# Self-loops of a graph convolution: products with the identity, or ones on the diagonal

## What was changed

In `build_and_convolve` GpSimd adds the 125x125 identity in place to the diagonal tile of each block of `adj`, one turn after the block was built, and a new semaphore `looped` counts these additions. TensorE waits for `looped` where it waited for ScalarE's copies. The two products with the identity for each block are gone from the first convolution and from the second. In `general`, which does not act here, VectorE writes the identity to the diagonal tiles at its end.

```diff
@@ build_and_convolve, semaphores
+        looped = sem("looped")
@@ build_and_convolve, order of the turns, for all engines
             turn(0, 0, build=True)
-            turn(1, 1, build=True)
-            turn(2, 0, build=True, convolve=True)
-            turn(3, 1, build=True, convolve=True, scale=True)
+            turn(1, 1, build=True, loops=True)
+            turn(2, 0, build=True, loops=True, convolve=True)
+            turn(3, 1, build=True, loops=True, convolve=True, scale=True)
             with eng.Fori(1, NB // 4) as r:
                 for k in range(4):
-                    turn(4 * r + k, k % 2, build=True, convolve=True, scale=True, split=True)
-            turn(NB - 1, 0, build=True, convolve=True, scale=True, split=True)
-            turn(NB, 1, convolve=True, scale=True, split=True)
+                    turn(4 * r + k, k % 2, build=True, loops=True, convolve=True, scale=True, split=True)
+            turn(NB - 1, 0, build=True, loops=True, convolve=True, scale=True, split=True)
+            turn(NB, 1, loops=True, convolve=True, scale=True, split=True)
             turn(NB + 1, 0, convolve=True, scale=True, split=True)
@@ build_and_convolve, GpSimd
                         pool.tensor_tensor(blk(s.h2[:, :, HID:2 * HID], t - 4), z[:, odd], blk(s.h2[:, :, 0:HID], t - 4),
                                            ALU.subtract).then_inc(lo_r, 1)
+                    if loops:
+
+                        pool.wait_ge(copied, (t + 1) * NCH)
+                        own = s.adj[0:BL, bass.ds((t - 1) * (N + BL), BL)]
+                        pool.tensor_tensor(own, own, s.ident16[0:BL, 0:BL], ALU.add).then_inc(looped, 1)
 
                 turns(pool, turn)
+                pool.wait_ge(looped, NB)
                 pool.wait_ge(lo_r, NB + 2)
@@ build_and_convolve, TensorE
                         if convolve and c == 2:
                             pe.wait_ge(fold.m_r, 1)
-                            pe.wait_ge(copied, t * NCH)
+                            pe.wait_ge(looped, t - 1)
                             pe.wait_ge(biased, t - 1)
                         if convolve:
                             while h * (NCH - 2) < (c - 1) * NB:
                                 for p in range(2):
-                                    pe.matmul(dst, s.adj[0:BL, bass.ds((t - 2) * N + h * BL, BL)],
-                                              s.h1[:, h, p * HID:(p + 1) * HID], start=(h == 0 and p == 0), stop=False,
-                                              skip_group_check=True)
+                                    mm = pe.matmul(dst, s.adj[0:BL, bass.ds((t - 2) * N + h * BL, BL)],
+                                                   s.h1[:, h, p * HID:(p + 1) * HID], start=(h == 0 and p == 0),
+                                                   stop=(h == NB - 1 and p == 1), skip_group_check=True)
                                 h += 1
                     if convolve:
-
-                        for p in range(2):
-                            mm = pe.matmul(dst, s.ident16[0:BL, 0:BL], blk(s.h1[:, :, p * HID:(p + 1) * HID], t - 2),
-                                           start=False, stop=(p == 1), skip_group_check=True)
                         mm.then_inc(conv, 1)
@@ convolve_and_slice, TensorE
-                steps = 2 * (NB + n)
+                steps = 2 * NB
                 for x in range(q * steps // of, (q + 1) * steps // of):
                     h, p = divmod(x, 2)
-                    if h < NB:
-                        mm = pe.matmul(bank(s, CV[c % 2], 128, 0, n * BL), s.h2[:, h, p * HID:(p + 1) * HID],
-                                       adj[:, c * CHUNK:c * CHUNK + n, h, :], start=(x == 0), stop=False, skip_group_check=True)
-                    else:
-                        k = h - NB
-                        mm = pe.matmul(bank(s, CV[c % 2], 128, k * BL, BL), s.h2[:, c * CHUNK + k, p * HID:(p + 1) * HID],
-                                       s.ident16[0:BL, 0:BL], start=False, stop=(x == steps - 1), skip_group_check=True)
+                    mm = pe.matmul(bank(s, CV[c % 2], 128, 0, n * BL), s.h2[:, h, p * HID:(p + 1) * HID],
+                                   adj[:, c * CHUNK:c * CHUNK + n, h, :], start=(x == 0), stop=(x == steps - 1),
+                                   skip_group_check=True)
```

More of the change, by code:

```diff
@@ L988, in _, with turn @@
                 start_at(dve, [biased], 1)
-                def turn(t, odd, build=False, convolve=False, scale=False, split=False):
+                def turn(t, odd, build=False, loops=False, convolve=False, scale=False, split=False):
                     for g in range(GROUPS):
@@ L1242, in _ @@
                         link(dve.memset(s.arena, 0.0))
+                        for b in range(NB):
+                            link(dve.tensor_copy(s.adj[0:BL, b * (N + BL):b * (N + BL) + BL], s.ident16[0:BL, 0:BL]))
             dve.end_ifs()
```

## The program it belongs to

```python
def _gcn_norm(edge_index, num_nodes):
    src, dst = (edge_index[0], edge_index[1])
    loop = jnp.arange(num_nodes, dtype=src.dtype)
    src = jnp.concatenate([src, loop])          # every node has an edge to itself
    dst = jnp.concatenate([dst, loop])
    deg = jax.ops.segment_sum(jnp.ones_like(dst, dtype=jnp.float32), dst, num_segments=num_nodes)
    deg_inv_sqrt = jnp.where(deg > 0, jax.lax.rsqrt(deg), 0.0)
    norm = deg_inv_sqrt[src] * deg_inv_sqrt[dst]
    return (src, dst, norm)

def _gcn_conv(x, W, b, src, dst, norm, num_nodes):
    h = x @ W                                   # 3125 x 128, then 3125 x 256
    msgs = h[src] * norm[:, None]
    return jax.ops.segment_sum(msgs, dst, num_segments=num_nodes) + b

h = jax.nn.relu(_gcn_conv(xn, W1, b1, src, dst, norm, n))
gnn = _gcn_conv(h, W2, b2, src, dst, norm, n)
x = x + gnn + mix(xn)
x = x + ffn(_layernorm(x))
```

## Where the time went without the edit

| | |
|---|---|
| time, median of 3 runs | 556.28 us (550.23 to 556.91) |
| profiled execution, own time | 557.97 us |
| its span, granted TensorE clock | 556.1 us, 0.941 |
| PE busy | 483.4 us (87%) |
| DVE busy | 362.5 us (65%) |
| ACT busy | 243.3 us (44%) |
| POOL busy | 240.9 us (43%) |

### Profiler output for the unedited kernel

The page is one execution under the profiler, slowest core; times in us unless marked ns, Lnnn a source line. Parts: engine busy times, 40 slices in busy tenths (PEclk is TensorE's granted clock), DMA queues, the critical chain, the costliest instruction groups (busy, mean ns, idle before and its releaser), DMA issues. The chain is left out here.

```text
span 556.1 us, 12048 instructions
## 1 busy us (share of the span) xinstructions
PE 483.4 (87%) x4046; PEld 352.4 (63%) x4046; DVE 362.5 (65%) x714; ACT 243.3 (44%) x513; POOL 240.9 (43%) x313
## 2 busy tenths in 40 slices
PE   2679799987999999999499899999999886686996
PEld 1235476666999999998246455655555553353996
DVE  5355657767888888883015878788877999336332
ACT  3235636544877777775001343344344444401000
POOL 4588576540021111111004666666665776482000
PEclk9969889997999999999699999999999998966799
DMA  5623112102000000000321114110111100000132
GB/s 140 151 63 106 53 56 66 47 28 3 3 2 1 0 0 0 0 0 2 116 63 46 35 38 119 37 37 28 30 38 39 46 1 1 5 7 1 46 100 86
DMA packets 25495, 22.79 MB, mean 41 GB/s; under 512 B 6242, under 2 KB 24587, under 8 KB 25324
## 3 DMA queue, kind: packets, MB, share of 16 engines
q1 hardware_dynamic: 21242, 18.07, 12.0%
q10 hardware_dynamic: 3250, 3.20, 1.9%
q0 software_dynamic: 960, 0.96, 0.8%
HBM read 15.81 MB, written 6.41 MB: 40 GB/s over the span
## 5 line engine op out<-in xcount | busy, mean ns | idle before, releaser
L1045 ACT ACTIVATE adj<-PS 125x500 f32 (+3 forms) x175 | 90.7, 566 | 25.8 <-PE PS L1077 23.8
L1088 PE MATMUL PS<-h_parts,adj 125*125 125x128 f16 x1250 | 94.1, 223 | 1.3 <-DVE yz L1005 1.2
L1522 PE MATMUL PS<-adj,h_parts 125*128 125x500 f16 (+1 forms) x350 | 82.8, 362 | 7.3 <-PEq L157 7.3
L1088 PEld LDWEIGHTS PS<-h_parts,adj 125*125 (+1 forms) x1250 | 83.5, 137 | 2.6 <-issue 1.6
L1021 POOL TENSOR_TENSOR h_parts<-yz,h_parts 125x128 f32 (+1 forms) x25 | 21.5, 860 | 120.8 <-ACT h_parts L1053 120.8
L777 PE MATMUL PS<-adj 128*125 128x512 f32 x100 | 55.5, 682 | 8.3 <-ACT adj L660 8.3
L1077 PE MATMUL PS<-agg_rows 128*125 128x125 f16 x625 | 60.2, 230 | 1.5 <-issue 1.4
L998 DVE TENSOR_TENSOR agg_rows<-iotaW,loT 128x750 f16<-128x750 f16 x100 | 57.5, 575 | 3.4 <-DVEq L73 2.7
L1522 PEld LDWEIGHTS PS<-adj,h_parts 125*128 125x128 f16 x350 | 32.9, 99 | 41.0 <-issue 11.2
L998 DVE TENSOR_TENSOR agg_rows<-iotaW,keyT 128x750 f16<-128x750 f16 x100 | 57.5, 575 | 0.0
L408 POOL TENSOR_TENSOR adj<-adj,minus_half 125x9 f32<-125x9 f32 (+2 forms) x30 | 47.5, 1585 | 20.0 <-DVE adj L505 12.2
(11 more groups left out here) (215 smaller groups left out, 841.6 us busy)
## 6 DMA issues: line engine op xcount, KB each, us to landing
adj<-in_x SPq DMA_DIRECT2D x50, 125.0 KB
xnT_spill<-adj SPq DMA_DIRECT2D x25, 125.0 KB, 2.3
out<-adj ACTq DMA_DIRECT2D x25, 125.0 KB
agg_rows<-dinv_spill SPq DMA_DIRECT2D x1, 1562.5 KB
keyT<-xnT_spill SPq DMA_DIRECT2D x9, 125.0 KB, 2.1
loT<-xnT_spill SPq DMA_DIRECT2D x8, 125.0 KB, 2.1
adj<-xnT_spill SPq DMA_DIRECT2D x8, 125.0 KB, 2.0
adj<-in_wkvT SPq DMA_DIRECT2D x1, 512.0 KB, 5.2
```

Source lines behind the costliest of these rows:

```text
L1045: act.activation(dst, src, ACT.Copy).then_inc(copied, 1)
L1088: pe.matmul(dst, s.adj[0:BL, bass.ds((t - 2) * N + h * BL, BL)], s.h1[:, h, p * HID:(p + 1) * HID], start=(h == 0 and p == 0), stop=False, ...
L1522: mm = pe.matmul(bank(s, CV[c % 2], 128, 0, n * BL), s.h2[:, h, p * HID:(p + 1) * HID], adj[:, c * CHUNK:c * CHUNK + n, h, :], start=(x == ...
```

## Measured

Faster: a run takes 2.4% less time than it did.

The changed kernel took 544.98 us (median of 10 launches, 537.83 to 548.17) where the kernel before took 556.28 us (median of 10 launches, 550.23 to 559.47): 11.3 us less. The ratio to the kernel before is 0.9761, 95% interval 0.9698 to 0.9823. The forecast was 550 us, a gain of 6.3 us.

The account below looks back on a forecast made before the run. TensorE was taken to bound the build stage and the second convolution, VectorE the end. Savings of 3.3 and 2.9 us, together 6.2 us, with GpSimd's additions hidden, gave 550 us, range 544 to 556 us.

Parts of the forecast that it names:

- 3.3 us for the first convolution: Build stage, TensorE-paced: two of 77 products per turn go, 50 in all at 67 ns, saving 3.3 us.
- 2.9 us for the second: Second convolution: fifty 125-column products go, 3.3 us at 67 ns, of which 2.9 us counted.
- 67 ns: Price per removed product: TensorE busy 39.26 of 40 us over 594 products in the steady build stage.
- a gain of over 2%: Whole kernel faster by over 2%: chance 0.08, against 0.87 for within 2%.
- a few that fall in slack: Second convolution, last chunk: its few removed products fall where TensorE has slack, so 2.9 of 3.3 us count.
- The additions on GpSimd: One 125x125 addition per turn, needed more than a turn later for all but the last block, should be hidden.
- the 0.9 us assumed: Time of one GpSimd addition in the build stage, from a similar one taking 562 to 935 ns.
- The forecast's way to a slower kernel: Build stage: 1.6 us additions hold VectorE, turn 5.85 us, costing 15 us, about 568 us; slower by over 2%: 0.05.
- the forecast had allowed 1 us there: End of the build stage: at most 1 us of GpSimd's additions shows.
- The tail: At 440 to 480 us VectorE, busy 35.37 us against TensorE's 28.77, paces the end.

## Looking back

### Why the forecast was wrong: right direction and right order of size in one stage, half the gain missing in the other

The forecast summed 3.3 us for the first convolution and 2.9 us for the second, 50 products of each at 67 ns, and came to 550 us. The kernel took 544.98 us, against 556.28 us before: just inside the stated range of 544 to 556 us, but with 11.3 us gained where 6.3 were forecast, a gain of over 2%, to which the forecast gave a chance of 0.08. The main cause of what was missed is in the second convolution, whose work is dealt out over slots, one for each block of the slice layer, four to a chunk: over the five chunks from slot 0 to slot 20 the profile shows 5.4 us less, and about 3.9 of them come from how the remaining products are spread over the slots, not from the products that were taken out.

**The step that failed: the second convolution's products, priced at TensorE's average of 67 ns each, less a few that fall in slack.** It took the second convolution as bound by TensorE up to its last chunk, because TensorE was busy 39.45 of 40 us from 320 to 360 us, and it had no term for how the remaining products are dealt out. But the last slot of each chunk was bound by VectorE: behind it TensorE waited for the scaling of the chunk, 4.6 us in six waits in the kernel before. The 0.55 us of idle time in that window was one such wait, and it was passed over; from 400 to 440 us TensorE was busy only 37.54 us:

```profile
400.00:440.00 40.00, 37.54 (x237) 23.60 (x236) 33.32 (x57) 17.18 (x27) 26.50 (x34) 1.00 0.12 33
```

The eight products with the identity stood in just that slot. The old split dealt 58 products to sixteen parts by number, though 50 of them take 214 ns from start to start and 8 only 55 ns; so the first three slots had more than their share (7.5 to 7.9 us) and the last had so little that TensorE stood until VectorE, 6.30 us after the slot's first product, came to the scaling. VectorE's program sets that place: six instructions, the first of which needs the logits that TensorE makes in the same slot, stand ahead of the scaling. A kernel with the scaling earlier in VectorE's program was not run.

**What the runs showed in its place.** With the products gone from both convolutions but the old split kept, a steady chunk took 30.23 us, as before (30.22), and the wait grew to 5.9 us: the forecast's 2.9 us would have been nothing over these chunks, which then took 143.60 us. With all products kept and only the wide ones dealt out evenly, the wait fell to 1.1 us and slot 0 to slot 20 took 139.62 us in place of 143.56. With both, the changed kernel has 138.15 us. So the change of `steps` from 58 to 50, which looks like bookkeeping in the diff, was worth 3.9 us, and the removal on top of it 1.5 us.

**The price of one short product was somewhat high.** The forecast had 67 ns; the start-to-start time of a 125-column product in the second convolution's stage is 55 ns, and that of a 512-column one 216 ns. The Trainium skill, page "VectorE: DVE Perf Modes", section "The TRN2 errata — SBUF-src ops pay a fixed extra latency per instruction", lists a matmul as max(60, 6 + columns) cycles at 2.4 GHz; worked out from that page, as an estimate, 125 columns are 131 cycles or 54.6 ns and 512 columns 216 ns, and the trace agrees with both. The number of columns was the thing to weigh the split by.

**The first convolution: mechanism right, term too small.** The forecast gave 3.3 us; the stage went from 132.60 to 128.35 us, 4.25 us, and with the products taken out there and nothing added it took 127.86 us. A steady turn fell by 0.20 us, not by 2 x 67 ns = 0.13. The average over all products was the wrong price for these two: the block of features that they read was named by a register. With the same two products reading a fixed block (one launch), the turn took 5.046 us instead of 5.162, so 0.12 us of a turn were the register form and only 0.09 us (5.046 to 4.954, without the products) the products. In the trace 0.31 us pass from the first identity product to the next turn's first product with the register, 0.12 without, and 0.12 too in the kernel before in the turns ahead of its loop, where the block is a constant. That the sequencer's register instructions for two turns pile up at this place is a reading of the trace; the run shows only that the register form costs the time.

**The additions on GpSimd are hidden, as forecast.** They take 404 ns on average in the loop, less than half of the 0.9 us assumed. With the additions alone and all products kept, a steady turn took 5.164 us (before 5.162) and the stage 132.74 us (132.60). The forecast's way to a slower kernel, in which the additions stretch to 1.6 us and hold VectorE, did not come: with the additions alone VectorE's one-hot tiles of 750 columns went from 542 to 546 ns at most, and VectorE has 0.9 us to spare in a turn of 5.2 us. The Trainium skill, page "SBUF — State Buffer", section "Who interferes with whom", says that GpSimd and VectorE share a port pair that one holds for a whole instruction while the other waits, and that VectorE operations with two inputs in SBUF take part in this. What agrees with it is on GpSimd's side: its 125x128 subtraction takes 562 ns at the quiet end of the stage and 935 ns in the loop of the kernel before, and the first two additions of the changed kernel, ahead of the loop, took 1.20 and 3.85 us beside one-hot tiles that VectorE ran back to back; eight tiles ran beside the second, at their usual 0.54 to 0.68 us each. The additions of the loop begin beside another VectorE instruction (line 1006), which reads PSUM:

```profile
141.83 3.85 POOL L1028 TENSOR_TENSOR adj<-adj,ident 125x125 f16<-125x125 f16 x1 [3.23 <-ACT adj L1052]
150.86 0.40 POOL L1028 TENSOR_TENSOR adj<-adj,ident 125x125 f16 x1
150.91 0.35 DVE L1006 SCALAR_TENSOR_TENSOR yz<-PS,dinv_cols,scaled_b 125x128 f32<-125x128 f32 x1 [0.33 <-POOL h_parts L1022]
```

So 404 ns may well be owed to the place of the additions in the turn; a kernel with them in another place was not run. TensorE waited once for an addition, the last, 0.6 us at the end of the stage, where the kernel before waited as long for VectorE; the forecast had allowed 1 us there.

**The tail came as forecast.** From slot 20 to slot 24 VectorE sets the pace, and both kernels take 27.0 us.

**What is left of the 11.3 us.** The change itself accounts for some 9.7 us of it, the first stage and the five chunks. The two profiles differ by 4.25 us in the first stage, 5.4 in the five chunks, 1.5 in the first chunk and 1.0 after slot 24, less 0.8 ahead of it all. The first chunk's 1.5 us is mostly TensorE's clock: granted 0.80 in the 25 us around it before, 0.86 after, and the run with the additions alone and all products kept took 13.38 us there at 0.86, as little as the changed kernel's 13.40. Whether the change makes the shorter stretch at 1.2 GHz more frequent was not tried and stays open.

### What to carry to other kernels

Where one engine's products are dealt out by number as filler between another engine's steps, weigh them by duration, and look at each slot of the period by itself: a wait of 0.6 us once in four slots is hardly visible in a window that is 98% busy (39.45 of 40 us here), but it says that anything taken out of that slot is worth nothing and anything moved out of the other slots is worth its full price. Read the list of waits for the whole stage before pricing a removal by the stage's average. When a product is taken out, price it with its operand's form: here a turn fell by 0.20 us for two products of 58 ns each, as their address was in a register.

### What was new of the hardware

Two products whose moving operand was named by a register, at the end of a turn, cost 0.12 us more in a steady turn of 5.162 us than the same products with a fixed operand (5.046 us). GpSimd's in-place float16 addition of 125x125 took 404 ns on average beside a VectorE instruction that reads PSUM, and once 3.85 us beside VectorE's back-to-back one-hot tiles, which kept their usual time. The last stages differ by some 8 us between launches of the same code: 73.4 us from the last product of the slice layer to the end in the profile before, 65.1 us in the run with the additions alone, in which nothing of those stages was changed; the granted clock from 490 us on was 0.81 in the first and 0.92 in the second.
